# A hand-written end for a pipelined attention block

### Which function is being tuned?

```python
x = x + layernorm(attention(layernorm(x)))   # softmax(q k^T * scale + mask) v, then @ w_o
W_eff = W + up_aux @ (lora_up @ (lora_down @ down_aux))
x = x + layernorm(layernorm(x) @ W_eff^T + b)
```

### Which lines change?

The loop now ends with the step that scores unit 63. In the step before, VectorE computes only an offset, and in the last step ScalarE forms `hid` of batch 6 from it; there VectorE also takes the shifts ahead of the additions of unit 60. Everything behind is written out for each engine. The feed-forward of batch 6 uses a bank of a score tile, the attention and the output of unit 62 use two more, VectorE forms `p_lo` of unit 63 in two pieces, and the output of unit 63 comes in two halves of two row groups each. The even and the odd head of units 62 and 63 are both added by VectorE, and the sums of both heads up to unit 61 are joined by GpSimd ahead of that. The three norms of batch 7, its residual additions and its store run in halves; GpSimd only takes the roots. The helpers `split_p`, `add_odd`, `scale_odd` and `copy_z` hold statements that stood in the steps, and `z=` and `to=` name the banks. The core of the diff:

```diff
+        END = TOTAL + LAG_S - 1
...
-            for s in range(LAG_Y, TOTAL + LAST_LAG + 1):
+            for s in range(LAG_Y, END + 1):
                 step(s // PAIR, s % PAIR)
...
+        u60, u61, u62, u63 = (Pos(0, TOTAL - 4 + n, 0) for n in range(4))
+        b6, b7 = Pos(0, TOTAL - GROUPS - 1, 0), u63
+        half_of = [slice(0, DIL // 2), slice(DIL // 2, DIL)]
+        work_banks = [t[:] for t in work]
+        score_banks = [score[0][:, (1 + h) * 512:(2 + h) * 512] for h in range(HG)]
+        u_banks = [[score[1][:, h * 512:h * 512 + 256] for h in range(HG)], [work[h][:, 0:256] for h in range(HG)]]
+        turned_hid = [score[1][:, 1024:1280], score[0][:, 0:256]]
+        ffn_banks = [score[0][:, 512:768], score[0][:, 1024:1280]]
...
-            sp.wait_ge(stored, 16 * (B + 1))
+            wait_batch(sp, x_mid_ready, b6, 1, 1)
+            sp.dma_start(x_res[:], x_of(b7.batch()).rearrange("(j r) d -> j r d", r=DIL)).then_inc(res_loaded, 16)
+            wait_batch(sp, x_out_ready, b6, 1, 1)
+            sp.dma_start(out_of(b6.batch()).rearrange("(j r) d -> j r d", r=DIL), x_out[:]).then_inc(stored, 16)
+            for n, rr in enumerate(half_of):
+                sp.wait_ge(half_out, n + 1)
+                sp.dma_start(out_of(b7.batch()).rearrange("(j r) d -> j r d", r=DIL)[:, rr, :], x_out[:, rr, :]).then_inc(stored, 16)
+            sp.wait_ge(stored, 16 * (B + 2))
...
+            split_p(u62)
+            add_odd(u60)
+            add_odd(u61)
+            wait_step(pool, added, u61, 1, 1)
+            wait_batch(pool, added_odd, u61, GROUPS - 1, u61.g)
+            pool.tensor_tensor(att[b7.par][:], att[b7.par][:], att_odd[b7.par][:], ALU.add).then_inc(att_joined, 1)
+            rsqrt(t_var[2], t_rstd[2], t_mv[2], stats_ready[2], var_ready[2], rstd_ready[2], b6)
+            wait_batch(pool, f_ln_ready, b6, 1, 1)
+            pool.tensor_tensor(x_out[:], f_ln[:], x_mid[:], ALU.add).then_inc(x_out_ready, 1)
+            for n in range(3):
+                for k, rr in enumerate(half_of):
+                    pool.wait_ge(half_var[n], k + 1)
+                    pool.tensor_tensor(t_rstd[n][:, rr], t_var[n][:, rr], neg_half[:, 0:DIL // 2], ALU.pow).then_inc(half_rstd[n], 1)
...
+            wait_step(pe, exp_ready, u62, 1, 1)
+            for r in range(DIL):
+                last = pe.transpose(score[0][:, r * P:(r + 1) * P], hid[:, r, :], ident[:])
+            last.then_inc(hidT_done, 1)
+            wait_step(pe, p_ready, u61, 1, 1)
+            wait_step(pe, added, u60, 1, 1)
+            attend_class(u61, 0, 0)
+            wait_step(pe, u_scaled, u60, 1, 1)
+            attend_local(u61, 0, 0)
+            shift_class(u63)
+            attend_local(u61, 1, 0)
+            attend_class(u61, 1, 0)
+            shift_local(u63)
+            wait_batch(pe, hidT_ready, b6, 1, 1)
+            for r in range(DIL):
+                last = pe.matmul(score[0][:, r * P:(r + 1) * P], hidT[:, r, :], weffT[:], start=True, stop=True)
+            last.then_inc(ffn_done, 1)
+            for h in range(HG):
+                wait_step(pe, z_ready, u61, HG, h + 1)
+                output(u61, h)
+            wait_step(pe, p_ready, u62, 1, 1)
+            attend_class(u62, 0, 0, z_score)
+            attend_local(u62, 0, 0, z_score)
+            attend_local(u62, 1, 0, z_score)
+            attend_class(u62, 1, 0, z_score)
+            pe.wait_ge(p63_lo_ready, 1)
+            wait_step(pe, added, u61, 1, 1)
+            attend_class(u63, 0, 0)
+            pe.wait_ge(p63_lo_ready, 2)
+            wait_step(pe, u_scaled, u61, 1, 1)
+            attend_local(u63, 0, 0)
+            attend_local(u63, 1, 0)
+            attend_class(u63, 1, 0)
+            for h in range(HG):
+                wait_step(pe, z_ready, u62, HG, h + 1)
+                output(u62, h, score_banks)
+            wait_step(pe, z_ready, u63, HG, HG)
+            for k in range(2):
+                for h in range(HG):
+                    for r in (2 * k, 2 * k + 1):
+                        last = pe.matmul(u_banks[k][h][:, (r - 2 * k) * P:(r - 2 * k + 1) * P], z_sb[u63.s % 2][h][:, r * P:(r + 1) * P],
+                                         vo[:, h * PAIRS_W + u63.g, :], start=True, stop=True)
+                last.then_inc(u63_done, 1)
+            for k in range(2):
+                pe.wait_ge(half_hid, k + 1)
+                for r in (2 * k, 2 * k + 1):
+                    last = pe.transpose(turned_hid[k][:, (r - 2 * k) * P:(r - 2 * k + 1) * P], hid[:, r, :], ident[:])
+                last.then_inc(half_hidT_done, 1)
+            for k in range(2):
+                pe.wait_ge(half_hidT, k + 1)
+                for r in (2 * k, 2 * k + 1):
+                    last = pe.matmul(ffn_banks[k][:, (r - 2 * k) * P:(r - 2 * k + 1) * P], hidT[:, r, :], weffT[:], start=True, stop=True)
+                last.then_inc(half_ffn_done, 1)
...
+                if PAIR * i + s == END:
+                    act.wait_ge(off_ready, 1)
+                    for r in range(DIL):
+                        last = act.activation(hid[:, r, :], x_mid[:, r, :], ACT.Identity, bias=t_off[:, r:r + 1], scale=t_rstd[1][:, r:r + 1])
+                    last.then_inc(hid_ready, 1)
...
+            split_p(u62)
+            wait_batch(act, hidT_done, b6, 1, 1)
+            act.activation(hidT[:], score[0][:, 0:512], ACT.Copy).then_inc(hidT_ready, 1)
+            scale_odd(u60)
+            copy_z(u61, work_banks)
+            wait_step(act, shifted, u63, 1, 1)
+            wait_step(act, p_ready, u63, 1, -1)
+            act.activation(p32[u63.s % 2][:], score[u63.s % 2][:], ACT.Exp, scale=exp_scale).then_inc(exp_ready, 1)
+            split_p(u63)
+            scale_odd(u61)
+            copy_z(u62, score_banks)
+            copy_z(u63, work_banks)
+            wait_batch(act, ffn_done, b6, 1, 1)
+            for k in range(2):
+                act.wait_ge(half_hidT_done, k + 1)
+                act.activation(hidT[:, 2 * k:2 * k + 2, :], turned_hid[k], ACT.Copy).then_inc(half_hidT, 1)
...
-                if pv.valid(TOTAL):
+                if PAIR * i + s < END:
+                    if pv.valid(TOTAL):
+                        add_even(pv)
+                    if ps.valid(TOTAL):
+                        shifts(ps)
+                else:
+                    shifts(ps)
                     add_even(pv)
-                if ps.valid(TOTAL):
-                    shifts(ps)
...
-                if tail[3]:
+                if tail[3] and PAIR * i + s == END - 1:
+                    wait_batch(dve, rstd_ready[1], pt[3], 1, 1)
+                    dve.scalar_tensor_tensor(t_off[:], t_mv[1][:, :, 0], -1.0, t_rstd[1][:], ALU.mult, ALU.mult).then_inc(off_ready, 1)
+                elif tail[3]:
                     norm_apply(hid, x_mid, 1, hid_ready, pt[3])
...
+            by_row = lambda t: t.rearrange("q (r d) -> q r d", r=DIL)
+            a = att[b7.par]
+            wait_batch(dve, ffn_done, b6, 1, 1)
+            dve.tensor_tensor(ffn[:], by_row(score[0][:, 0:512]), bias[:].unsqueeze(1).to_broadcast([P, DIL, D]), ALU.add).then_inc(ffn_ready, 1)
+            add_even(u61)
+            for k, cols in enumerate((slice(0, CLS), slice(CLS, SC))):
+                wait_step(dve, p_hi_ready, u63, 2, k + 1)
+                if k == 0:
+                    wait_step(dve, z_done, u63, 1, -3)
+                dve.tensor_tensor(p_lo[u63.s % 4][:, cols], p32[u63.s % 2][:, cols], p_hi[u63.s % 4][:, cols], ALU.subtract).then_inc(p63_lo_ready, 1)
+            wait_batch(dve, ffn_ready, b6, 1, 1)
+            norm_stats(DIL, ffn, t_stats[2], t_mv[2], stat_step[2], stats_ready[2], b6)
+            norm_apply(f_ln, ffn, 2, f_ln_ready, b6)
+            dve.wait_ge(att_joined, 1)
+            for h in range(HG):
+                wait_step(dve, u_done, u62, HG, h + 1)
+                wait_step(dve, (added, u_scaled)[h], u61, 1, 1)
+                dve.reciprocal(rden[h][:], by_row(score_banks[h])[:, :, 0]).then_inc(rden_ready, 1)
+                wait_step(dve, rden_ready, u62, HG, h + 1)
+                if h:
+                    dve.wait_ge(u62_added, 1)
+                for r in range(DIL):
+                    last = dve.scalar_tensor_tensor(a[:, r, :], by_row(score_banks[h])[:, r, :], rden[h][:, r:r + 1], a[:, r, :], ALU.mult, ALU.add)
+                last.then_inc(u62_added, 1)
+            dve.wait_ge(u62_added, 2)
+            def stats7(n, src, k):
+                rr = half_of[k]
+                for r in range(2 * k, 2 * k + 2):
+                    last = dve.bn_stats(t_stats[n][:, r, :], src[:, r, :])
+                last.then_inc(half_stats, 1)
+                dve.wait_ge(half_stats, 2 * n + k + 1)
+                for r in range(2 * k, 2 * k + 2):
+                    last = dve.bn_aggr(t_mv[n][:, r, :], t_stats[n][:, r, :])
+                last.then_inc(half_mv, 1)
+                dve.wait_ge(half_mv, 2 * n + k + 1)
```

(114 more changed lines are left out.)

### Where does the old version spend its time?

The page is one execution under the profiler, slowest core; times in us unless marked ns, Lnnn a source line. Parts: engine busy times, 40 slices in busy tenths (PEclk is TensorE's granted clock), DMA queues, the critical chain, the costliest instruction groups (busy, mean ns, idle before and its releaser), DMA issues.

```text
span 678.4 us, 21653 instructions
## 1 busy us (share of the span) xinstructions
PE 607.2 (90%) x8677; PEld 458.7 (68%) x8677; DVE 539.4 (80%) x1587; ACT 487.4 (72%) x812; POOL 496.0 (73%) x296
## 2 busy tenths in 40 slices
PE   3776999999999999999999999999999999997831
PEld 1743677777777767776777777776777677775731
DVE  1447687789989988999889997998898998899243
ACT  2045688888878877887788797887788778885420
POOL 3033578888789888887789878987888778895452
PEclk9767899999999999999999999999999999999775
DMA  4000000001001100100001000100010000100000
GB/s 163 1 0 17 2 18 3 3 17 33 3 3 34 28 8 3 34 18 19 1 4 39 28 2 3 34 29 6 3 34 19 18 3 3 33 3 2 1 32 15
DMA packets 16248, 12.15 MB, mean 18 GB/s; under 512 B 4271, under 2 KB 13716, under 8 KB 16148
## 3 DMA queue, kind: packets, MB, share of 16 engines
q1 hardware_dynamic: 15680, 10.62, 5.3%
q10 hardware_dynamic: 468, 0.15, 0.1%
HBM read 6.44 MB, written 2.10 MB: 13 GB/s over the span
## 4 chain that ended last, share of the span: by engine, by line
PE 71%; DVE 13%; issue 7%; ACT 5%; POOL 2%; DMA 1%; ACTq 0%; POOLq 0%; DVEq 0%
PE work L526 15%; PE score L456 11%; PE work L500 10%; PE score L463 7%; PE work L517 7%; PE work L449 4%; PE score L473 3%; PE work L450 3%; PE work L451 3%; DVE blk_max L815 2%; DVE turned L810 2%; PE work L576 2%; DVE att L802 1%; ACT y_sb L692 1%; ACT p_hi L704 1%
## 5 line engine op out<-in xcount | busy, mean ns | idle before, releaser
L398 POOL TENSOR_TENSOR p_lo<-p,p_hi 128x1536 f16<-128x1536 f32 x64 | 199.0, 3109 | 1.0 <-ACT p_hi L704 0.9
L391 POOL TENSOR_TENSOR y_lo<-y_sb,y_hi 128x1024 f16<-128x1024 f32 x64 | 136.6, 2135 | 78.6 <-ACT y_hi L702 78.5
L526 PE MATMUL work<-vo,z_sb 128*128 128x128 f32 x1024 | 131.6, 282 | 2.9 <-ACT z_sb L714 2.9
L692 ACT ACTIVATE y_sb<-work 128x512 f32<-128x512 f32 x128 | 76.3, 596 | 74.0 <-PE work L451 71.3
L810 DVE STREAM_TRANSPOSE turned<-score 128x1536 f32<-128x1536 f32 x64 | 112.9, 1765 | 20.3 <-PE score L463 20.0
L526 PEld LDWEIGHTS work<-vo,z_sb 128*128 128x128 f32 x1024 | 119.5, 192 | 9.4 <-ACT z_sb L714 4.4
L815 DVE TENSOR_REDUCE blk_max<-turned 128x48 f32<-128x1536 f32 x64 | 112.2, 1753 | 2.2
L719 ACT ACTIVATE p<-score,g_max 128x1536 f32<-128x1536 f32 x64 | 98.6, 1541 | 1.1 <-PE score L463 1.1
L733 ACT ACTIVATE u_sb<-work,rden 128x128 f32<-128x128 f32 x224 | 63.8, 368 | 42.8 <-DVE rden L798 42.8
L404 POOL TENSOR_TENSOR att_odd<-att_odd,u_sb 128x512 f32<-128x512 f32 x56 | 74.8, 1336 | 22.8 <-ACT u_sb L733 22.8
L714 ACT ACTIVATE z_sb<-work 128x512 f32<-128x512 f32 x128 | 68.6, 583 | 11.2 <-PE work L500 6.9
(11 more groups left out here) (138 smaller groups left out, 1141.9 us busy)
## 6 DMA issues: line engine op xcount, KB each, us to landing
x_in<-_attn_hidden_states_dram SPq DMA_DIRECT2D x8, 256.0 KB, 3.1
xn<-xn SPq DMA_DIRECT2D x32, 64.0 KB, 2.2
x_res<-_attn_hidden_states_dram SPq DMA_DIRECT2D x8, 256.0 KB, 2.8
out_dram<-x_out SPq DMA_DIRECT2D x8, 256.0 KB, 2.1
y_lo<-shift SPq DMA_DIRECT2D x64, 2.0 KB, 1.7
wq_sb<-in_L_attn_w_q_dram SPq DMA_DIRECT2D x1, 512.0 KB, 4.8
wk_sb<-in_L_attn_w_k_dram SPq DMA_DIRECT2D x1, 512.0 KB, 5.7
wv_sb<-in_L_attn_w_v_dram SPq DMA_DIRECT2D x1, 512.0 KB, 6.9
```

The lines of the kernel that those rows point to most:

```text
L391: pool.tensor_tensor(y_lo[p.s % 4][:].rearrange("d h g r i -> d (h g r i)"), y_sb[p.s % 2][:].rearrange("d h n -> d (h n)"), y_hi[p.s % 4] ...
L398: pool.tensor_tensor(p_lo[p.s % 4][:], p32[p.s % 2][:], p_hi[p.s % 4][:], ALU.subtract).then_inc(p_ready, 1)
L526: last = pe.matmul(work[h][:, r * P:(r + 1) * P], z_sb[p.s % 2][h][:, r * P:(r + 1) * P], vo[:, h * PAIRS_W + p.g, :], start=True, stop=True)
L692: act.activation(y_sb[py.s % 2][:, h, :], work[h][:], ACT.Copy).then_inc(y_copied, 1)
```

### How fast was the old version?

| | before |
|---|---|
| time, median of 3 runs | 675.09 us (674.46 to 678.23) |
| profiled execution: its time, its span | 680.16 us, 678.4 us |
| TensorE matmul busy | 607.2 us, 90% |
| VectorE busy | 539.4 us, 80% |
| ScalarE busy | 487.4 us, 72% |
| GpSimd busy | 496.0 us, 73% |

### What was expected?

TensorE was taken to set the pace up to the last scores, then a chain of handovers; 10 us up to unit 63's output and 6 us in the last part, together 16 us, gave 660 us, range 655 to 667.

### Did it help?

The kernel now needs 2.7% less time.

The changed kernel takes 658.15 us (median of 4 runs, 655.46 to 660.89), beside 676.66 us for the kernel before on the same chips: a ratio of 0.9732 (95% interval 0.9697 to 0.9768), which is 18.5 us by the medians. The profiled executions are 655.46 us (span 653.7) and 680.16 us (span 678.4).

The account below looks back on a forecast made before the run.

Parts of the forecast that it names:

- VectorE was slowed in `hid` and turned the last scores late, which costs 4.3 us: Behind unit 63's scores: VectorE, in `hid` until 620.6 us, turned scores complete at 616.2; ScalarE taking `hid` frees 4.3 us.
- Shifts ahead of unit 60's additions give about 1.3 us more: Ahead of the last shifts: putting shifts before unit 60's additions gives about 1.3 us beyond the 4.3 from `hid`.
- Old durations for the new order: Up to unit 63's output: walking the new order with old durations ends it near 642 us, 10 us earlier.
- Both attentions back to back in 2.7 us each: Units 62 and 63: with unit 62 in banks of its own, both attentions run back to back, 2.7 us each at full clock.
- The last part saves 6 us: From unit 63's output to the end, 26.3 us before: fewer GpSimd additions, a scaling gone and halves save 6 us.
- The root: In the last part: stays at about 1.0 us a call, partly covered by the other half's norm of some 0.6 us.
- the transfer: In the last part: the transfer stays at 2.4 us.
- the sixteen scaled additions: In the last part: VectorE must first finish sixteen scaled additions of 0.29 us.
- VectorE slowed again beside GpSimd's roots and additions, the way to a slower kernel: Five VectorE groups: the slowdown seen in `hid`, 4.8 instead of 1.1 us, returns; 18.5 us back, about 678 us; slower chance 0.02.

### Why the forecast time held, and which steps of it did not

All times are of the end stretch, from the end of the last unit's unshifted scores to the end of the run: 62.2 us before, 43.2 after, 19.1 less; by the medians the kernel went from 676.7 to 658.2 us.

**The cause.** The work behind the last scores is one chain of handovers, and the change takes waits out of it in three places. Undone one at a time in the changed kernel, each made the end stretch longer: `hid` of batch 6 back on VectorE by 5.8 us, unit 62 back in the shared PSUM banks by 5.1 us, the last three norms whole by 4.0 us. These sum to 14.9 of 19.1 us. The other 4.2 us lie in what was not undone by itself (the feed-forward of batch 6 behind unit 61's attention, `p_lo` of unit 63 on VectorE, fewer additions on GpSimd), or in parts that help each other. With only `hid` moved in the kernel before, unit 61's attention started 9.5 us behind the scores, and 7.1 after the full change, which takes the feed-forward out from ahead of it. By the ratios of the medians the three are 6.6, 7.1 and 4.4 us, each with an interval of some 4 us either way, so their sizes and what is left over are rough.

**VectorE was slowed in `hid` and turned the last scores late, which costs 4.3 us: right.** The turn came 4.35 us behind the scores before and 0.05 us after, and with `hid` put back into the changed kernel unit 61's attention started 4.3 us later. Before, the four operations took 4.82 us beside GpSimd's 1.28 and 3.19 us operations, and 1.11 us where GpSimd was idle. They were not slowed evenly (ns, shortest, median and longest of the four):

```profile
L782 DVE TENSOR_SCALAR hid<-x_mid,t_mv,t_rstd x4: 294/818/3122, 615.8 to 617.5; 128x128 f32<-128x128 f32 x4
```

One took 3.12 us and another 0.29. The Trainium skill's page "SBUF — State Buffer", section "SBUF: two separate sides", says that VectorE and GpSimd share one pair of ports under an exclusive lock, held for a whole instruction, which VectorE needs in its two-port modes or with two SBUF inputs; the trace agrees, 4.82 against 1.11 us and one operation nearly as long as GpSimd's 3.19; no run took GpSimd's work away there. With `hid` moved to ScalarE, where it took 1.64 us, and nothing else changed, the kernel went from 676.95 to 671.31 us.

**Shifts ahead of unit 60's additions give about 1.3 us more: not seen on the path.** The shift row was made 5.6 us behind the scores after the change, and 7.1 us in the kernel before with only `hid` moved. But TensorE used it 8.9 us behind the scores, when its transfer of 1.6 us had long landed; unit 61's attention was released by the additions, which stood behind the shifts. There the order may have cost time instead; it was not undone alone.

**Old durations for the new order: the step that was mis-sized.** The forecast walked the new order with durations of the old trace, but both attentions at full clock, and put the gain up to the last output at 10 us; it was 13.3. With 6 us for the last part it had 16 us in all, where the medians differ by 18.5: the time held because the term was too small by 3.3 us only. How the 3.3 us divide between the clock and other steps of the walk was not measured. The old rows hold a lower granted clock (0.81 and 0.71 of full speed), and the shorter waits removed it: the feed-forward of batch 6 took 2.07 us before and 1.16 after, four attention products 0.61 and 0.38. What that is worth was measured apart: matmuls that nobody reads, put into TensorE's idle time of the kernel before, shortened the end stretch by 6.3 us, 4.9 of them up to the last output, and brought the kernel from 676.95 to 669.60 us. With `hid` back in the changed kernel, twenty such matmuls took 2.1 of the 5.8 us off again; the other 3.7 stayed. The Trainium skill's page "TensorE: Matmul & The Clock Gate", section "What's actually happening", says that a gate passes half the pulses (1.2 GHz) after idle time and all (2.4 GHz) when TensorE has been busy; the trace agrees: behind 5.29 us of idle time the four products took 0.58 to 0.63 us, at a granted clock of 0.76 in that stage, and 0.38 where that time was filled, at 1.00.

**Both attentions back to back in 2.7 us each: right.** Units 62 and 63 start 2.50 us apart after the change (624.37 and 626.87). With unit 62 in the shared banks TensorE waited 3.36 us for VectorE between them, and its granted clock fell to 0.76 in the stage behind. Not all of that is the banks': VectorE stood in batch 6's last norm and began unit 62's additions 1.9 us after the output was complete.

**The last part saves 6 us: right in size.** It went from 26.3 to 20.6 us. Halves hide the roots and the matmuls' handovers: whole, the same engines needed 24.5 us. Some terms were off. The root was put at about 1.0 us a call and took 0.69 to 0.77 for a half; the transfer was put at 2.4 us and the store of a half took 2.1. Of the sixteen scaled additions the first four ran before unit 63's output ended: unit 62's eight took 2.6 us with their reciprocals (631.83 to 634.42, the output ended at 633.15), unit 63's 3.1 with theirs.

**VectorE slowed again beside GpSimd's roots and additions, the way to a slower kernel: did not come.** VectorE's norms took 0.60 us for two row groups, beside a root and without one (1.11 for four before). Where the two engines met, GpSimd paid: its addition beside VectorE's `p_lo` took 1.85 us instead of 1.27.

### What carries over to other kernels?

Measure the end of a pipelined kernel from the last event that all versions share, and read it stage by stage with the granted clock beside it. There a wait can count twice: the engines behind it start late, and TensorE's clock was low or fell behind waits of 5.3 and 3.4 us here, but not behind one of 1.0 us; so do not carry durations measured behind a wait into an order without it. What removed waits here was a slow operation off the engine that the chain needs next, banks of its own for a unit that would wait only to reuse one, and halves, so that two engines work on the same norm.

### What did the runs show that was not expected?

Matmuls whose result nobody reads made the kernel before 1.1% faster (669.60 against 676.95 us), where the whole rewrite gained 2.7%; no stage got longer by them. In the last part of the changed kernel TensorE's twelve matmuls still run at half clock (0.50 between 644.2 and 647.7 us), where such matmuls gained the kernel before 1.3 us; whether they would here was not tried. And in the changed kernel the chain now runs through batch 6's last norm, which looked harmless, at the point where VectorE could add unit 62 (timeline after):

```profile
626.11 1.85 POOL L426 TENSOR_TENSOR att_odd<-att_odd,u_sb 128x512 f32<-128x512 f32 x1 [4.27 <-ACT u_sb L806]
...
628.11 1.27 POOL L495 TENSOR_TENSOR att<-att,att_odd 128x512 f32<-128x512 f32 x1
...
629.74 1.02 POOL L420 TENSOR_TENSOR t_rstd<-t_var,neg_half 128x4 f32<-128x4 f32 x1
630.79 1.12 DVE L948 TENSOR_SCALAR f_ln<-ffn,t_mv,t_rstd 128x128 f32<-128x128 f32 x4 [2.65 <-POOL t_rstd L420]
...
631.83 0.18 DVE L1139 RECIPROCAL rden<-score 128x4 f32<-128x4 f32 x1
```

VectorE idles 2.65 us for GpSimd's root, which stands behind two additions, and unit 62's additions stand behind that norm. Whether another order gains there was not tried.
